# Rows of the K/V table and of the gather buffers padded from 192 to 256 floats in a graph attention kernel

## The diff under test

A row of the K/V table in HBM gets 256 floats (1024 bytes) instead of 192 (768 bytes), and so do the stage that is stored to it and the four gather buffers. K and V stay in the first 192 floats. The last 64 floats of the stage are set to zero once by VectorE, and SyncE's stores wait for that. Every gather and every table store moves whole rows, with the padding.

```diff
+ROW = 256
...
-    kv_table = nc.dram_tensor("kv_table", [NODES_PAD, 2 * DIM], fp32).ap()
+    kv_table = nc.dram_tensor("kv_table", [NODES_PAD, ROW], fp32).ap()
...
-        kv_stage = sb("kv_stage", [P, 2, CHUNK, 2 * DIM])
+        kv_stage = sb("kv_stage", [P, 2, CHUNK, ROW])
...
-        kv = [sb(f"kv{s}", [P, GROUP_TILES, 2 * DIM]) for s in range(SLOTS)]
+        kv = [sb(f"kv{s}", [P, GROUP_TILES, ROW]) for s in range(SLOTS)]
...
+        padding_ready = sem("padding_ready")
...
+            sp.wait_ge(padding_ready, 1)
             for h in range(2):
                 load_x(0, h)
                 write_kv(0, h)
...
         @block.vector
         def _(dve):
+            nc.vector.memset(kv_stage[:, :, :, 2 * DIM:ROW], 0.0).then_inc(padding_ready, 1)
             nc.vector.memset(acc[:, :], 0.0)
...
-                    nc.scalar.copy(kv_stage[:, h, t, :], table_ps[t][:, 0:2 * DIM])
+                    nc.scalar.copy(kv_stage[:, h, t, 0:2 * DIM], table_ps[t][:, 0:2 * DIM])
```

## The computation

```python
Q_h = (x @ Wq + bq).reshape(N, H, D)
K_h = (x @ Wk + bk).reshape(N, H, D)
V_h = (x @ Wv + bv).reshape(N, H, D)
E = (edge_attr @ We + be).reshape(-1, H, D)
score = K_h[src_idx] * Q_h[dst_idx] / sqrt(D) * E
score = exp(clip(score.sum(-1, keepdims=True), -5.0, 5.0))
msg = V_h[src_idx] * score
wV = segment_sum(msg, dst_idx, num_segments=N)
Z = segment_sum(score, dst_idx, num_segments=N)
h_out = (wV / (Z + 1e-06)).reshape(N, H * D)
out = layernorm(x + h_out)
```

## The kernel as it stood

| | before |
|---|---|
| time, median of 3 | 2121.27 us |
| span of the profiled execution | 2121.2 us |
| PE busy | 1826.1 us (86%) |
| DVE busy | 1223.4 us (58%) |
| POOL busy | 1553.3 us (73%) |
| ACT busy | 306.6 us (14%) |
| packets of the gather queue (q0) | 77376, 158.57 MB |
| packets of the other queue (q1) | 128032, 126.94 MB |
| mean DMA rate over the span | 135 GB/s |
| DMA busy share, 0 to 50 us | 0.72, at 256 GB/s |
| DMA busy share, 500 to 1000 us | 0.50, at 132 GB/s |

### One profiled run, no edit

The page is one execution under the profiler, slowest core; times in us unless marked ns, Lnnn a source line. Parts: engine busy times, 40 slices in busy tenths (PEclk is TensorE's granted clock), DMA queues, the critical chain, the costliest instruction groups (busy, mean ns, idle before and its releaser), DMA issues.

```text
span 2121.2 us, 41833 instructions
## 1 busy us (share of the span) xinstructions
PE 1826.1 (86%) x8210; PEld 1580.0 (74%) x8210; DVE 1223.4 (58%) x3399; ACT 306.6 (14%) x1385; POOL 1553.3 (73%) x1642
## 2 busy tenths in 40 slices
PE   6988888888888888888888888888888888888874
PEld 4877777777777777777777777777777777777763
DVE  5555555555555555555555555555555555555546
ACT  6111111111111111111111111111111111111114
POOL 2777777777777777777777777777777777777772
PEclk8555555555555555555555555555555555555555
DMA  7554454544545454545444454454544545554561
GB/s 254 157 132 133 131 134 131 134 132 132 133 130 134 131 134 132 132 133 131 133 131 134 130 134 133 131 133 131 135 132 132 134 131 133 131 134 130 134 160 50
DMA packets 205419, 285.63 MB, mean 135 GB/s; under 512 B 58816, under 2 KB 137667, under 8 KB 205283
## 3 DMA queue, kind: packets, MB, share of 16 engines
q0 software_dynamic: 77376, 158.57, 29.0%
q1 hardware_dynamic: 128032, 126.94, 21.2%
HBM read 274.28 MB, written 11.00 MB: 134 GB/s over the span
## 4 chain that ended last, share of the span: by engine, by line
POOL 27%; DMA 26%; DVE 23%; issue 16%; DVEq 7%; PE 1%; ACT 1%; POOLq 0%; SPq 0%; ACTq 0%
POOL kv L370 27%; DMA kv<-kv_table,idx 25%; DVE prod L475 5%; DVE score L496 5%; DVE msg L465 5%; DVEq L487 5%; DVE hot_bf L449 3%; DVE acc L491 1%; DVE prod L481 1%; DVEq L449 1%; DVE hot L456 1%; DVE clipped L503 1%; DVEq L491 0%; PE banks L670 0%; DVE stats L556 0%
## 5 line engine op out<-in xcount | busy, mean ns | idle before, releaser
L370 POOL DMA_INDIRECT kv<-kv_table,idx x1612 | 1532.0, 950 | 512.4 <-issue 423.5
L694 PE MATMUL banks<-w_all,edge 97*128 97x96 f32 x3224 | 806.2, 432 | 243.7 <-DVE prod L481 235.9
L694 PEld LDWEIGHTS banks<-w_all,edge 97*128 97x128 f32 x3224 | 717.9, 328 | 289.5 <-issue 208.0
L722 PEld LDWEIGHTS banks<-hot,msg 128*104 128x104 f32 x3224 | 657.5, 294 | 79.3 <-issue 69.8
L722 PE MATMUL banks<-hot,msg 128*104 128x32 f32 x3224 | 594.1, 349 | 1.6 <-DVE msg L465 1.5
L475 DVE TENSOR_TENSOR prod<-kv,banks 128x384 f32<-128x384 f32 x403 | 223.3, 554 | 617.5 <-DMA kv<-kv_table,idx 609.4
L712 PE MATMUL banks<-q_diag,hot_t 128*128 128x384 bf16 x1209 | 465.5, 523 | 3.9
L627 ACT ACTIVATE msg<-clipped 128x32 f32<-128x32 f32 x403 | 92.4, 229 | 1480.0 <-DVE clipped L503 1461.7
L481 DVE TENSOR_TENSOR prod<-prod,banks 128x384 f32<-128x384 f32 x403 | 223.0, 553 | 13.9
L465 DVE TENSOR_TENSOR msg<-kv,msg 128x384 f32<-128x384 f32 x403 | 222.1, 551 | 1.5 <-ACT msg L627 1.5
L496 DVE TENSOR_REDUCE score<-prod 128x32 f32<-128x384 f32 x403 | 220.0, 546 | 0.1
(11 more groups left out here) (48 smaller groups left out, 166.7 us busy)
## 6 DMA issues: line engine op xcount, KB each, us to landing
edge<-in_edge_tiles SPq DMA_DIRECT2D x403, 192.0 KB, 2.6
q_diag<-q_table SPq DMA_DIRECT2D x1612, 18.0 KB
kv<-kv_table,idx POOLq DMA_INDIRECT x1612
kv_table<-kv_stage SPq DMA_DIRECT2D x10, 480.0 KB, 3.5
q_table<-q_parts SPq DMA_DIRECT2D x5, 720.0 KB, 3.2
x_buf<-in_x_tiles SPq DMA_DIRECT2D x10, 240.0 KB, 2.9
node_rows<-in_x_rows SPq DMA_DIRECT2D x1, 2100.0 KB
out_nodes<-y SPq DMA_DIRECT2D x10, 210.0 KB
```

Of the source, the lines that this page charges most:

```text
L370: nc.gpsimd.indirect_dma_start(out=kv[u][:, j, :], out_offset=None, in_=kv_table, in_offset=bass.IndirectOffsetOnAxis(ap=idx[u][:, j:j + 1 ...
L694: last = nc.tensor.matmul(e_ps[b1][:, j * DIM:(j + 1) * DIM], edge[s1][:, j * TILE:(j + 1) * TILE], w_edge, start=True, stop=True)
L722: last = nc.tensor.matmul(sum_ps[b1], msg[b1][:, j, :], hot[slot(u, -1)][:, j, :], start=(j == 0), stop=(j == GROUP_TILES - 1))
```

## Measured

The edit cost 0.68% of the run time.

The changed kernel takes 2135.4 us (median of 4 runs, 2134.48 to 2137.96) beside 2121.34 us for the kernel before: a ratio of 1.0068 with a 95% interval of 1.0054 to 1.0083. It is slower by about 14 us; 2124 us was forecast, with 2131 as the upper end.

The account below looks back on a forecast made before the run. The prediction took the edge loop to be bound by GpSimd's issuing of gathers, its 2022 us unchanged. It added 1.5 us at the start, 1 at the end and 0.3 for later gathers to 2121.3: about 2124 us, range 2119 to 2131.

Parts of the forecast that it names:

- The issue time follows the rows, not their bytes: Edge loop: GpSimd's gather issue, 0.947 us in the median, follows its 128 rows, so the interval stays near 1.25 us.
- The rival: Edge loop: issue time follows bytes, 0.947 us x 1/3 x 1612 = 509 us more, so 2630 us; no separate chance given.
- So the loop keeps its 2022 us: Edge loop: 1612 issues, one starting every 1.254 us, still take 2022 us with the wider rows.
- Gathers land perhaps 0.3 us later, which costs time once: Edge loop: gather queue's DMA share grows from 29% to about 39%; gathers land 0.3 us later, paid once, not per group.
- The start and the end: Before the first gather: about 1 us for stores plus 0.5 us contention; at the end, 1 us for a late group's gather.
- A table store's landing: Ahead of the loop: stores grow from 480 to 640 KB, each taking about 4.5 us instead of 3.5.
- The memset: Ahead of the loop on VectorE: estimated 0.6 us, hidden because VectorE then waited for a transfer ending at 8.88 us.
- The sum: Whole kernel: 2121.3 + 1.5 + 1 + 0.3 = about 2124 us.
- The terms outside the loop: Start and end of the kernel: 1.5 us ahead of the first gather and 1 us at the end.
- the chance of a slower kernel: Whole kernel: 0.22 for slower, beside 0.70 for within 0.2% and 0.08 for faster.

## Afterwards

### Why the prediction was wrong

**The main cause.** The kernel became slower because its wider gathers land later, so that VectorE's multiply of the messages (`msg` from `kv` and the scores, both in SBUF) ends later and covers more of the start of one gather issue in 16, which is prolonged by it, from 0.997 to 1.114 us on average; and the gather issues on GpSimd set the pace of the loop, whose pauses between two issues never exceed 0.32 us. With the changed kernel's rows kept and only VectorE's loop body made three times as long, which takes away two of three restarts of that loop, after each of which VectorE comes late, and so most of these overlaps, the time went from 2135.4 to 2121.4 us (ratio to the kernel before 1.0004, interval 0.9994 to 1.0014).

All the steps can be read in the traces. From the start of a group's last issue to VectorE's first use of its rows it takes 2.66 us on average before and 2.77 after. In one group of four the multiply ends 0.18 us after the next issue's start before, and 0.29 us after it with the change. Sorting the changed kernel's issues between 120 and 2020 us by how long the multiply still ran at their start gives their mean length:

| multiply still runs for | issues | mean issue |
|---|---|---|
| 0.20 to 0.25 us | 8 | 1.058 us |
| 0.25 to 0.30 us | 49 | 1.096 us |
| 0.30 to 0.35 us | 30 | 1.141 us |
| 0.35 to 0.40 us | 5 | 1.181 us |
| 0.40 to 0.45 us | 2 | 1.226 us |
| VectorE idle at the start | 775 | 0.946 us |

An issue under the multiply is prolonged by the overlap less about 0.13 us. Summed over all issues that start while the multiply runs (excess over 0.946 us each), and taken off the loop, this leaves the same loop, 2014.5 to 2015.9 us, in every kernel that was run:

| kernel | excess | loop | loop less excess |
|---|---|---|---|
| rows of 192 floats (before) | 6.2 us | 2022.1 us | 2015.9 us |
| rows of 256 floats (the change) | 17.4 us | 2032.5 us | 2015.1 us |
| the same, gathers of 192 floats | 5.7 us | 2021.1 us | 2015.4 us |
| the same, GpSimd's loop three times as long | 17.7 us | 2032.5 us | 2014.8 us |
| the same, six more gathers ahead of the loop (one run) | 16.7 us | 2031.2 us | 2014.5 us |
| the same, VectorE's loop three times as long | 3.4 us | 2017.9 us | 2014.6 us |
| rows of 320 floats | 33.1 us | 2048.5 us | 2015.4 us |
| rows of 192 floats, 128 KB more per group on the other queue | 30.0 us | 2045.6 us | 2015.6 us |

The Trainium skill, SBUF — State Buffer, section "SBUF: two separate sides", names such a conflict: VectorE and GpSimd share a pair of ports, and of a VectorE operation with two SBUF inputs and a GpSimd operation that reads SBUF, the one that starts first has the pair for its whole instruction, and the other is blocked. The traces agree on the kind of operation: issues of the changed kernel that started under VectorE's product with a PSUM bank (316 of them), under its clip of the scores, which has one input (275), or while VectorE was idle all average 0.946 us; those under the multiply of the messages, and to a smaller degree under the comparison that makes `hot_bf` (0.962 us, 19 issues), which has two SBUF inputs too, are longer. They agree that the order decides: in all eight kernels together, 34 of the 37 multiplies that had started at most 0.03 us ahead of an issue took 0.59 to 0.62 us instead of 0.55, and their issues kept 0.942 to 0.951 us. They do not agree on the whole instruction: multiplies that began 0.4 to 0.6 us after an issue's start (279 of them before the change) ran in their usual 0.55 us beside it. That the part of an issue that is held up is its read of the indices is an inference; no run isolated it.

**"The issue time follows the rows, not their bytes": right, but for the median alone.** The median is 947 ns with rows of 768 bytes before the change, and 946 ns with rows of 1024 and of 1280 bytes. The rival, an issue time that follows the bytes and costs 509 us more, is excluded.

**"So the loop keeps its 2022 us": the step that failed.** The interval of 1.254 us from one issue to the next, an average over 1612 issues, was taken as a constant of the instruction. The loop held 6.2 us that came from about 100 prolonged issues, a share that moves with where VectorE stands; it became 17.4 us. The traces of before showed it: a mean of 950 ns over a median of 947, a maximum of 1322, and once in four groups an issue of about 1.0 us beside a VectorE multiply.

**"Gathers land perhaps 0.3 us later, which costs time once": over-sized, and then wrongly dismissed.** VectorE gets them 0.11 us later (2.77 - 2.66), and the gather queue's share of the DMA engines rose to 35.1%, not to 39%. The cost is not once: by way of VectorE's phase, that is, of where it stands when an issue starts, it comes back about 100 times, at about 0.11 us each: 17.4 - 6.2 = 11.2 us of issue time, beside a loop that is 10.4 us longer.

**The start and the end: about right, and small.** 1.5 and 1 us were forecast, 1.15 and 1.28 measured in the profiled executions. The first does not stand clear of the scatter: three other kernels with the same stores of 640 KB issued their first gather at 46.2 to 46.4 us and one at 48.1, against 47.63 with the change; with stores of 480 KB it came at 46.47 us before and at 45.21 in the kernel with extra loads on the other queue. A table store's landing grew from 3.5 to 3.8 us where 4.5 was expected. The memset takes the 0.6 us that was estimated and is hidden, as forecast. At the end the late group waited 11.66 us for its gather instead of 10.99.

**The sum.** 2124 us was forecast for 2135.4; of the missing 11 us about 10 are the loop's. The terms outside the loop came near what one trace shows, in part by luck where the scatter is as large as the term, and the chance of a slower kernel, 0.22, was too low for a path on which an engine's issue rate had no slack at all.

### What to carry to other kernels

Where one engine's issues set the pace, compare the mean of its instruction with the median and the maximum, and look at what other engines do when the long ones start; a difference of 3 ns in the mean of 1612 issues was the handle of this case. An engine off the critical path, here VectorE with about 1.5 us per group spent waiting for the gathered rows, can still slow the one on it by its phase alone, so a change that moves data later is not free because a queue is half empty. Making a loop body longer on an engine that is not the bottleneck can pay, if the restart of its loop is what pushes it into the other's way: it brought back all 14 us here. Some 3 us of that were there to be had in the kernel before as well (its excess of 6.2 us against 3.4), by this account; that kernel was not run with VectorE's longer loop.

### What the runs showed of the hardware that was not expected

- An indirect gather of 128 rows occupies GpSimd for 0.946 to 0.947 us in the median, with 0.30 us more to the next one, at 768, 1024 and 1280 bytes per row alike.
- An issue that starts while VectorE runs a float32 multiply of two SBUF operands ends 0.82 us after that multiply (1037.30 - 1036.48 before the change, 1003.37 - 1002.55 after it); a multiply that has less than about 0.13 us to run does not prolong it. Overlaps later in the issue did not prolong it: before the change `hot_bf`, `hot` and the multiply itself ran against the last part of the group's fourth issue, which stayed at 0.946 to 0.947 us.
- The delay goes the other way too, and costs nothing here, as VectorE has idle time. VectorE's clip of the scores prolonged no issue, but was itself prolonged when it started in the last 0.05 us ahead of one: 153 such clips of the changed kernel average 0.231 us, and the median of the others is 0.181 us. Its group on the pages before and after:

```profile
L503 DVE TENSOR_SCALAR clipped<-score 128x32 f32<-128x32 f32 x403 | 73.6, 183 | 13.8
...
L507 DVE TENSOR_SCALAR clipped<-score 128x32 f32<-128x32 f32 x403 | 81.7, 203 | 13.8
```

- The restart of VectorE's loop left it idle 0.40 to 0.43 us ahead of its first operation with four groups in the loop's body, and 0.58 us with twelve.
- Extra traffic of 128 KB per group delayed the gathers' landing more on the other queue (2.66 to 2.97 us from the last issue of a group to VectorE's first use) than as wider rows of the gather itself (2.77 us). Why was not tried.
